# Softmax sums of the last head pair as products with a block of ones, and new instruction orders, in a gated attention kernel

### What does this kernel compute?

```python
def reference(x, W_K, W_Q, W_V, W_O, hidden_states, W1, b1, W2, b2):
    xn = _layernorm(x)
    k, q, v = (jnp.einsum('ihd,bpd->biph', w, xn) for w in (W_K, W_Q, W_V))
    scores = jnp.einsum('biph,biqh->biqp', k, q)
    attn = jax.nn.softmax(causal(scores) / np.sqrt(64), axis=-1)
    z = jnp.einsum('biph,biqp->biqh', v, attn)
    s = W_O applied to z of all heads
    g = _silu(relu(xn @ W1 + b1) @ W2 + b2)
    return x + s * g
```

### What was edited?

The sums of the last pair are products of a 64-column block of ones with the added probabilities (LS.0, LS.1) and with the masked probabilities of the last two slots (LS.2, LS.3), so that they stand on all partitions of a head; VectorE takes reciprocals of 256 columns of them (RL) and multiplies the outputs where they lie in PSUM (LZ). The additions A.7.4 and A.7.5, LL, LR and the copies LE are gone. The addition of the input moves to GpSimd (LQ), as does the last addition of the first half of the outputs; the second half leaves on ScalarE's DMA queue. The semaphore of the copies that repeat part of less_max is now three, one for each buffer. All lists have a new order; three of the five F steps are left out, and the gate (G) moves behind RR.6.

```diff
@@ ORDER @@
...
     "pe": [
...
-        "S.6.5 PV.6.0 PV.6.1 PV.6.2 PV.6.3 PV.6.4 PV.6.5 S.7.0 S.7.1 S.7.2 S.7.3 S.7.4 S.7.5 L.6 PV.7.0 PV.7.1 PV.7.2",
-        "PV.7.3 PV.7.4 O.0 O.1 O.2 O.3 O.4 O.5 LL.0 LL.1 LR.0 LR.1 PV.7.5 O.6 LO.0 LO.1",
...
+        "S.6.2 B.7.3 PV.4.4 PV.4.5 B.7.4 S.6.3 S.6.4 B.7.5 S.6.5 PV.5.0 PV.5.1 PV.5.2 PV.5.3 PV.5.4 PV.5.5 S.7.0 S.7.1",
+        "S.7.2 S.7.3 S.7.4 S.7.5 L.5 L.6 O.0 O.1 PV.6.0 PV.6.1 PV.6.2 PV.6.3 PV.6.4 PV.6.5 LS.0 LS.1 LS.2 LS.3 PV.7.0",
+        "PV.7.1 PV.7.2 PV.7.3 PV.7.4 PV.7.5 O.2 O.3 O.4 O.5 O.6 LO.0 LO.1",
...
     "dve": [
...
-        "B.7.4 B.7.5 RR.4 T.7 M.6.5 G M.7.0 M.7.1 M.7.2 M.7.3 M.7.4 RR.5 M.7.5 RR.6 A.7.4 A.7.5 LL.0 LL.1 LZ.0 LP LZ.1",
-        "LO.0 LO.1",
...
+        "M.6.4 M.6.5 T.7 M.7.0 M.7.1 RR.4 M.7.2 RR.5 M.7.3 M.7.4 M.7.5 RL.0 RR.6 G RL.1 LZ.0 LP LZ.1 LO.0 LO.1",
...
     "pool": [
...
-        "Z.3 A.6.5 A.7.1 A.7.2 A.7.3 Z.4 Z.5 Z.6",
...
+        "A.6.4 A.6.5 A.7.1 A.7.2 A.7.3 Z.4 Z.5 Z.6 LQ",
...
@@ -233,13 +232,13 @@
         b2_sb = consts_sb[:, BANK + STEP + FC:BANK + STEP + FC + 1]
         b2_neg = sb("b2_neg", [P, 1])
         ident = sb("ident", [P, P])
-        ones = sb("ones", [P, 32])
+        ones = sb("ones", [P, 64])
         part_max = [sb(f"part_max{i}", [P, 2, QT]) for i in (0, 1)]
 
 
         row_max = [sb(f"row_max{i}", [P, 2, QT, BLOCK]) for i in (0, 1)]
         turned = [sb(f"turned{i}", [P, 2, QT, BLOCK]) for i in (0, 1)]
-        recip_last = sb("recip_last", [P, 2 * QT])
+        recip_last = sb("recip_last", [P, OWN])
         z_last = sb("z_last", [P, OWN])
         warm = prob[:, 0, 0, :]
         stats = sb("stats", [P, TILES, 6])
@@ -324,7 +324,7 @@
         end = pairs[end_pair]
         spare = pairs[(end_pair + 1) % 3]
         finish = pairs[(end_pair + 2) % 3]
-        last_bank = [spare[:, 1, :], spare[:, 0, :]]
+        last_sums_bank = [spare[:, 1, :], spare[:, 0, :]]
 
         last_z = [z_ps, end[:, 1, :]]
 
@@ -336,9 +336,6 @@
                 return [(z_ps, STEP * j, OWN, j == TILES - 1)]
             first = [(last_z[0], STEP * j, HALF, STEP * (j + 1) == HALF)] if STEP * j < HALF else []
             return first + [(last_z[1], max(STEP * j, HALF), OWN, j == TILES - 1)]
-
-        def last_columns(i):
-            return [(h, t) for h in (0, 1) for t in range(i * QT // 2, (i + 1) * QT // 2)]
 
         def bank_of(e):
             pair, half = entry[e]
@@ -412,11 +409,10 @@
                         sp.dma_start(recip_wide[p % 2][lo_half(h), :],
                                      recip_rows[p % 2][h:h + 1, :].to_broadcast([DH, OWN]))\
                           .then_inc(r_in[p % 2], 16)
-            for i in (0, 1):
-                sp.wait_ge(fin_chain, 2 * i + 2)
-                half = slice(i * HALF, (i + 1) * HALF)
-                sp.dma_start(out_t[:, half], sig[:, half]).then_inc(out_done, 16)
-            sp.wait_ge(out_done, 32)
+            sp.wait_ge(first_final, 1)
+            sp.dma_start(out_t[:, 0:HALF], z_last[:, 0:HALF]).then_inc(out_done, 16)
+            sp.wait_ge(out_done, 16)
+            sp.wait_ge(last_out_done, 16)
 
         @block.gpsimd
         def _(pool):
@@ -480,6 +476,16 @@
                     pool.wait_ge(r_in[p % 2], 32 * (p // 2 + 1))
                     pool.wait_ge(z_out, p + 1)
                     nc.gpsimd.tensor_tensor(z[:, p, :], z[:, p, :], recip_wide[p % 2], ALU.mult).then_inc(z_done, 1)
+                if e[0] == "LQ":
+
+                    pool.wait_ge(late_in, 32)
+                    pool.wait_ge(most_gated, 1)
+                    nc.gpsimd.tensor_tensor(xq_sb[:, :], xq_sb[:, :], sig[:, :], ALU.add).then_inc(most_added, 1)
+
+            pool.wait_ge(fin_chain, 1)
+            pool.wait_ge(most_added, 1)
+            nc.gpsimd.tensor_tensor(z_last[:, 0:HALF], z_last[:, 0:HALF], xq_sb[:, 0:HALF], ALU.add)\
+                .then_inc(first_final, 1)
 
         @block.tensor
         def _(pe):
@@ -649,7 +655,7 @@
                     claim(e)
                     pe.wait_ge(summing, (p + 1) * SUMS)
                     for k in range(4):
-                        last = mm(bank_of(e)[k * 32:(k + 1) * 32, 0:HALF], ones[:, :],
+                        last = mm(bank_of(e)[k * 32:(k + 1) * 32, 0:HALF], ones[:, 0:32],
                                   acc[p % 2][:, k // 2, (k % 2) * (OWN // 2):(k % 2 + 1) * (OWN // 2)],
                                   start=True, stop=True)
                     last.then_inc(sums_full, 1)
@@ -671,26 +677,29 @@
                     if p == LAST - 2:
                         last.then_inc(most_summed, 1)
 
-                if e[0] == "LL":
-
-                    i = e[1]
-                    pe.wait_ge(summing, LAST * SUMS + (SUMS if i else SUMS_AFTER[FIRST_HALF_SLOTS - 1]))
-                    pe.wait_ge(sums_free, LAST)
-                    pe.wait_ge(max_free, PAIRS * NB)
-                    pe.wait_ge(exp_done, PAIRS * NS)
-                    for n, (h, t) in enumerate(last_columns(i)):
-                        last = mm(last_bank[i][:, n:n + 1], acc[LAST % 2][:, h, t * P:(t + 1) * P], ones[:, 0:1],
-                                  start=True, stop=True)
-                    last.then_inc(last_sums, 1)
-                if e[0] == "LR":
-
-                    i = e[1]
-                    pe.wait_ge(last_recip, i + 1)
-                    for n, (h, t) in enumerate(last_columns(i)):
-                        last = mm(last_bank[i][lo_half(h), (t % (QT // 2)) * P:(t % (QT // 2) + 1) * P],
-                                  recip_last[:, i * QT + n:i * QT + n + 1].to_broadcast([P, DH]),
-                                  ident[:, :], start=True, stop=True)
-                    last.then_inc(spread, 1)
+                if e[0] == "LS":
+
+                    n = e[1]
+                    out = last_sums_bank[min(n, 1)]
+                    if n == 0:
+                        pe.wait_ge(summing, LAST * SUMS + SUMS_AFTER[FIRST_HALF_SLOTS - 1])
+                        pe.wait_ge(sums_free, LAST)
+                        pe.wait_ge(max_free, PAIRS * NB)
+                        pe.wait_ge(exp_done, PAIRS * NS)
+                    if n < 2:
+                        for h in (0, 1):
+                            last = mm(out[lo_half(h), 0:HALF], ones[:, :], acc[LAST % 2][:, h, n * HALF:(n + 1) * HALF],
+                                      start=True, stop=n == 0)
+                    else:
+                        slot = LAST * NS + FIRST_HALF_SLOTS + n - 2
+                        pe.wait_ge(masked, slot + 1)
+                        for j, col in SLOTS[FIRST_HALF_SLOTS + n - 2][0]:
+                            for h in (0, 1):
+                                last = mm(out[lo_half(h), STEP * j - HALF:HALF], ones[:, :],
+                                          prob[:, slot % RING, h, col:col + queries_of(j)],
+                                          start=False, stop=j == TILES - 1)
+                    if n in (0, 3):
+                        last.then_inc(last_sums, 1)
                 if e[0] == "LO":
                     i = e[1]
                     pe.wait_ge(z_last_done, i + 1)
@@ -810,10 +819,9 @@
                     if (p + 1) * OWN > CHUNKS * 3 * CHUNK:
                         act.wait_ge(w1_lo_done, 1)
                     copy(z[:, p, :], z_ps[:, :]).then_inc(z_out, 1)
-                if e[0] == "LE":
-                    i = e[1]
-                    act.wait_ge(pv_done, LAST * NS + (NS if i else FIRST_HALF_SLOTS))
-                    copy(z_last[:, i * HALF:(i + 1) * HALF], last_z[i][:, 0:HALF]).then_inc(z_last_out, 1)
+
+            act.wait_ge(fin_chain, 3)
+            act.dma_start(out_t[:, HALF:OWN], z_last[:, HALF:OWN]).then_inc(last_out_done, 16)
 
         @block.vector
         def _(dve):
@@ -930,52 +938,42 @@
                         last = nc.vector.scalar_tensor_tensor(out=cut, in0=cut, scalar=HIGHEST, in1=seen,
                                                               op0=ALU.min, op1=ALU.mult)
                     last.then_inc(masked, 1)
-                if e[0] == "A":
-
-                    _, p, s = e
-                    a, slot = acc[p % 2], p * NS + s
-                    dve.wait_ge(masked, slot + 1)
-                    for i, (j, col) in enumerate(SLOTS[s][0]):
-                        q0 = STEP * j
-                        dve.wait_ge(summing, p * SUMS + SUMS_AFTER[s - 1] + i)
-                        nc.vector.tensor_tensor(a[:, :, q0:OWN], a[:, :, q0:OWN],
-                                                prob[:, slot % RING, :, col:col + queries_of(j)], ALU.add)\
-                            .then_inc(summing, 1)
                 if e[0] == "RR":
                     p = e[1]
                     dve.wait_ge(sums_in, 16 * (p + 1))
                     nc.vector.reciprocal(recip[:, :], recip[:, :]).then_inc(recip_done, 1)
-                if e[0] == "LL":
+                if e[0] == "RL":
                     i = e[1]
```

(44 more changed lines are left out.)

### What does the profiler show before the change?

One profiled execution on the slowest core, in us unless ns is written; L12 is line 12 of the kernel. 1 busy time (PEld: TensorE's weight loads), 2 busy tenths in 40 slices (PEclk: granted clock), 3 DMA queues, 4 the chain that ended last, 5 costly groups with the idle time before them and its releaser, 6 DMA issues.

```text
span 152.3 us, 3275 instructions; the slowest of 8 cores (151.2 to 152.3 us)
## 1 busy us (share of the span) xinstructions
PE 145.6 (96%) x1180; PEld 103.9 (68%) x1180; DVE 107.0 (70%) x287; ACT 99.2 (65%) x191; POOL 89.7 (59%) x87
## 2 busy tenths in 40 slices
PE   6699999999999999999999999999999999999991
PEld 4486887478558648856888585878676575975580
DVE  1765988368999999857885929597775549832564
ACT  3389964997668537858977798947686636941010
POOL 7258000006828896058712699998999699699230
PEclk9999999999999999999999999999999999999998
DMA  4898000000000000000100011010001100212202
GB/s 103 209 292 319 16 4 2 2 18 0 4 6 13 4 0 15 4 0 17 58 17 11 0 28 60 21 55 19 5 0 44 49 1 1 72 22 70 72 0 69
DMA packets 6523, 6.49 MB, mean 43 GB/s; under 512 B 3020, under 2 KB 4588, under 8 KB 6508
## 3 DMA queue, kind: packets, MB, share of 16 engines
q1 hardware_dynamic: 6220, 6.03, 13.7%
q10 hardware_dynamic: 288, 0.26, 0.6%
HBM read 5.41 MB, written 0.29 MB: 37 GB/s over the span
## 4 chain that ended last, share of the span: by engine, by line
PE 89%; ACT 4%; DMA 2%; DVE 2%; issue 1%; DVEq 0%
PE z_ps L642 20%; PE pair L618 19%; PE pair L601 9%; PE pair L628 6%; PE pair L497 5%; PE pair L506 4%; PE pair L502 4%; PE pair L664 4%; PE pair L566 3%; PE pair L652 3%; PE pair L567 3%; PE pair L568 2%; DMA tokens<-x 2%; PE pair L642 2%; ACT less_max L703 1%; PE pair L682 1%
## 5 line engine op out<-in xcount | busy, mean ns | idle before, releaser
L474 POOL TENSOR_TENSOR acc<-acc,prob 128x768 f32<-128x768 f32 (+5 forms) x44 | 52.7, 1199 | 11.8 <-DVE prob L930 7.4
L784 ACT ACTIVATE prob<-pair 128x896 f32<-128x896 f32 (+4 forms) x48 | 36.9, 814 | 11.6 <-PE pair L628 10.6
L642 PE MATMUL z_ps<-prob,vals 128*64 128x256 f32 (+7 forms) x240 | 32.1, 405 | 0.0
L912 DVE TENSOR_REDUCE part_max<-pair 128x2 f32<-128x1024 f32 x16 | 19.4, 1220 | 9.6 <-PE pair L601 9.4
L642 PEld LDWEIGHTS z_ps<-prob,vals 128*64 128x64 f32 x240 | 15.4, 136 | 14.6 <-issue 9.5
L905 DVE CUSTOM_DVE_ANT_0 pair<-pair,consts_sb,part_max 128x256 f32<-128x256 f32 (+1 forms) x32 | 18.3, 623 | 9.1 <-PE pair L601 8.1
L703 ACT ACTIVATE less_max<-turned 4x128 fp32r<-4x128 f32 x64 | 19.6, 307 | 5.9 <-DVE turned L985 5.1
L467 POOL COPY acc<-prob 128x128 f32<-128x128 f32 x8 | 2.3, 289 | 34.9 <-DVE prob L930 33.5
L618 PE MATMUL pair<-q_hi,k_hi 64*128 64x448 f32 (+7 forms) x128 | 21.0, 313 | 0.3 <-ACT gate L770 0.2
L618 PE MATMUL pair<-q_hi,k_lo 64*128 64x448 f32 (+7 forms) x128 | 20.9, 311 | 0.0
L618 PE MATMUL pair<-q_lo,k_hi 64*128 64x448 f32 (+7 forms) x128 | 20.9, 310 | 0.0
(11 more groups left out here) (103 smaller groups left out, 252.4 us busy)
## 6 DMA issues: line engine op xcount, KB each, us to landing
tokens<-recip_rows SPq DMA_DIRECT2D x14, 128.0 KB, 2.9
early<-wqkv SPq DMA_DIRECT2D x3, 384.0 KB, 8.7
wo_sb<-wo SPq DMA_DIRECT2D x1, 512.0 KB, 8.9
less_max<-less_max SPq DMA_DIRECT2D x8, 51.0 KB
tokens<-x ACTq DMA_DIRECT2D x2, 128.0 KB, 4.1
tokens<-x SPq DMA_DIRECT2D x2, 128.0 KB, 3.7
early<-w SPq DMA_DIRECT2D x1, 256.0 KB, 6.4
early<-wqkv SPq DMA_DIRECT2D x1, 256.0 KB, 6.6
```

What stands on the lines that cost most here:

```text
L474: nc.gpsimd.tensor_tensor(a[:, :, q0:OWN], a[:, :, q0:OWN], prob[:, slot % RING, :, col:col + queries_of(j)], ALU.add)\
L642: last = mm(bank[lo_half(h), q0 % bank_queries(p):q0 % bank_queries(p) + q1 - q0], vals[(p // 2) % 2][:, j, (p % 2) * P + h * DH:(p % 2) * ...
L784: nc.scalar.activation(prob[:, slot % RING, :, 0:width], pair_of(e)[:, :, 0:width], ACT.Exp)\
L912: last = nc.vector.tensor_reduce(out=part_max[p % 2][:, :, t], in_=banks[:, :, 0:width], axis=AX_X, op=ALU.max)
```

### How fast was the old version?

| | |
|---|---|
| median of 3 runs | 154.98 us |
| the profiled execution's own time | 154.32 us |
| its span, slowest core | 152.3 us |
| TensorE busy | 145.6 us (96%), 1180 matmuls |
| VectorE busy | 107.0 us (70%) |
| ScalarE busy | 99.2 us (65%) |
| GpSimd busy | 89.7 us (59%) |

### What was predicted before the run?

TensorE was taken to bound the end: 154.5 - 0.8 (sums) - 0.5 (fillers) + 0.7 (wait), with 0.3 less for the final chain, gives 153.6 us. With possible order costs, 153.8 us was predicted, 8 in 10 between 152.0 and 156.0.

### What happened to the run time?

Change in run time: -0.58%.

The kernel takes 153.86 us in the median of 13 runs (153.18 to 155.08), against 155.03 us before. The ratio is 0.9942, with a 95% interval from 0.9916 to 0.9968: about 0.9 us less, clear of the noise and within 2%. (The median of before also holds runs in which a die was disturbed; the ratio leaves them out.)

What follows compares the result with a forecast made beforehand.

Steps and rivals of the forecast that it cites:

- first step: Late stretch: TensorE is busy 15.00 of 15 us, so only its work that goes or its new waits move the end.
- The new sums, estimated at 2.0 us for 2.75 us: Last pair on TensorE: new sums of 2.0 us replace one-column sums and spreading products of 2.75 us, saving 0.8 us.
- The filler products, 0.5 us saved: TensorE: three of five filler pairs go, at most 0.9 us, of which 0.5 us is kept as saving.
- The sums of pair 6 asked for too early, 0.7 us lost: Pair 6's sums are asked for some 4 us sooner, while GpSimd added until 131.3 us: 0.7 us of TensorE wait.
- The reciprocals on VectorE hidden: Two reciprocals, about 1.7 us each, and the gate's 3.35 us lie under TensorE's work, so TensorE hardly waits.
- The shorter final chain, 0.3 us: End of the kernel: a shorter final chain takes 0.3 us less.
- The new order may cost a little elsewhere: Outside the summed terms, the new order may cost a little; no separate size given.
- The way to a slower kernel, reciprocals queued behind a DMA wait of VectorE: GpSimd doesn't get ahead, reciprocals queue: TensorE waits 3 us more, 156.8 us; slower by over 2% had chance 0.12.

### Why was the prediction right in its time, and which steps missed?

The forecast was 153.8 us, no change beyond 2%, and 153.86 us was measured. Its first step, that the end belongs to TensorE and that only its work and its waits count, held, and so did the price of the new sums. The rest of the sum came out by misses that cancelled, and that is luck.

**The main cause of the measured gain** is that TensorE needs 1.7 us less from the first scores to the last matmul: 118.8 us before, 117.15 us on the five of eight cores that wait for nothing late in the changed kernel. Two parts make it up.

The new orders bring 0.6 us. With them and the old sums, and two projections moved into a gap, the same stretch took 118.2 us on the two cores without a late wait. Without the moved projections every core had one further wait of 0.7 us, and with that taken off the mean of all eight is 118.3 us. Of the 0.6 us, 0.2 us is a wait of the first scores for ScalarE, which all eight cores had before and none has in the new order:

```profile
PE pair L618 <- ACT gate L770: 0.2, 1, 0.2
```

The rest is spread: added up from start to start, the scores take 0.3 us less, the maxima and the projections of keys, queries and values another 0.3 us less, and the output projections, which the new list cuts in two, 0.2 us more. Which neighbours in the list do this was not tried.

The new sums bring the other 1.1 us, down to 117.15 us. The sums with their spreading take 2.70 us before and 1.99 us after, which is 0.7 us. Another 0.3 us lies in the products with the values: in the mean of the cores they take 33.5 to 33.6 us in the kernel before and in the three runs with only the new sums or only the new orders, where the last of these steps, PV.7.5, stands apart from the others, and 33.2 us in the changed kernel, where all stand together. The last 0.1 us is in the last projections.

That VectorE, with two long reciprocals more, doesn't eat this gain rests on a third part of the change, the additions that went to GpSimd. With them back on VectorE the stretch took 117.9 us, because the last product waited for VectorE's scaling.

A head that is 0.4 us longer, 0.2 us of late waits in the mean of the cores and 0.2 us of tail leave 0.9 us in the mean span, 151.6 to 150.7 us.

Neither sums nor orders show the gain alone. The new sums in the old order took 154.07 us, ratio 0.9978 (0.9937 to 1.0018), with 118.6 us in that stretch: they cut the output projections in two there, which took 5.55 us for 5.25. The new orders with the old sums took 154.84 us, ratio 1.0006 (0.9977 to 1.0034): without the new sums between the values of the last two pairs, every core waited 0.7 us for a bank.

**The new sums, estimated at 2.0 us for 2.75 us.** Right: 1.99 us for 2.70.

**The filler products, 0.5 us saved.** This step failed. Three of the five F steps, products whose results are not used, went, and the first scores started 0.4 us later, at 29.84 us instead of 29.42 in the mean. Two things make this up. The first projection starts at 9.64 and not 9.30 us. It starts late in all six kernels with the new lists (9.5 to 9.6 us) and in neither with the old ones, so it comes with the lists, which have two F steps ahead of it where the old list had one, and an unused product, D.3, right in front of it; which of these does it was not tried. And on six cores TensorE then waits 0.2 to 1.2 us at its first maxima for VectorE's low part of the queries, where it did not wait before. From the first projection to those maxima two of the fillers went: the two cores without this wait take 3.9 us where the kernel before took 4.2, but the mean of all is 4.4. Filler work in front of a wait came back as waiting.

**The sums of pair 6 asked for too early, 0.7 us lost.** This step failed too. The prediction let GpSimd keep its old pace, with pair 6 added at 131.3 us. In the changed kernel GpSimd had it at 129.27 us, and TensorE ran the sums of pairs 5 and 6 from 129.14 us on with no wait that the view of waits shows. The first row is GpSimd's start on pair 6 in the kernel before, the others are from the changed kernel:

```profile
120.26 0.29 POOL L467 COPY acc<-prob 128x128 f32<-128x128 f32 x1 [1.33 <-PE pair L652]
...
118.27 0.29 POOL L463 COPY acc<-prob 128x128 f32<-128x128 f32 x1
...
125.48 3.79 POOL L470 TENSOR_TENSOR acc<-acc,prob 128x512 f32<-128x512 f32 x4
...
129.14 1.07 PE L658 MATMUL pair<-acc,ones 128*32 128x256 f32 x16
```

Before, GpSimd stood still for 1.33 us until TensorE's sum of pair 4, at 119.45 us, freed its buffer. In the new list that sum runs at 107.30 us, and GpSimd starts pair 6 at once, 2.0 us earlier. Where an engine seems to be late for lack of speed, look first at what it waits for.

**What was left out is the wait that did arise.** O.6, the output projection of pair 6, waits 0.6 us on the two slowest cores for reciprocals that go through DRAM. They come about when they came before (GpSimd's scaling with them starts at 144.99 us, before at 144.86), but TensorE is now there 1.1 us earlier, at 145.70 us. Two runs that started those trips earlier removed that wait and made another: 154.32 us, with 1.4 us of waiting for the maxima on the slowest core, and 158.37 us, with 1.7 us for the repeated columns. So the wait is shown, and its price to the kernel stays open.

**The reciprocals on VectorE hidden.** Right in size (1.76 and 1.75 us for an estimated 1.7) and in that they lie under TensorE's work, thanks to the additions on GpSimd: with them back on VectorE the last product waited 0.4 to 0.9 us on seven cores. The kernel then took 153.91 us, ratio 0.9953, which can't be told from the change's 0.9942, since its tail was shorter by 0.4 us.

**The shorter final chain, 0.3 us.** Missed: from the last matmul to the end of the span it is 3.54 us instead of 3.38. With the last additions and both stores back at their old places it was 3.18 us, so it is their move that lengthens it.

**"The new order may cost a little elsewhere".** It brought 0.6 us between the first scores and the last matmul instead.

**The way to a slower kernel, reciprocals queued behind a DMA wait of VectorE.** It did not come. VectorE waited 4.6 us for such a transfer ahead of the last pair's masks on the slowest core, but TensorE had other work and did not wait for it.

### What carries over to other kernels?

When one engine is busy all the time, add up the stretches between landmarks that all cores share (first scores, last matmul, end) before and after; that finds gains and losses which a comparison of totals hides. A step taken out of a list also takes away the cover that it gave to a wait behind it, so an ablation has to put something of like length in its place. Before steps move, follow every serial chain of small DMAs that feeds the end, here three round trips on one queue, and keep slack for the slowest of them. When the engine that sets the time gets faster, such a chain turns into a wait without getting any longer itself.

### What did the runs show of the hardware?

A wait of TensorE near the end can cost more than its length, and the length alone does not tell when. The two clearest cases are in the run with the new orders, the old sums and two projections in a gap. On one core 2.17 us of waiting came with a granted clock of 0.50 to the end, and four matmul records that take 1.13 us took 2.08. From 125 to 140 us, ahead of this wait, TensorE had been busy for 15.00 of 15 us at 1.00. On the slowest core of that run a wait of only 0.81 us, right behind 1.84 us of one-column products, was followed by a granted clock of 0.50 between 147 and 150 us, and the 16 records of the spreading took 1.73 us instead of 1.14. On another core of it a wait of 0.70 us left the clock at 1.00, and so did the 0.61 us of the changed kernel. In the second run with earlier round trips the clock fell behind waits of 1.74 and 1.52 us on two cores, and stayed at 1.00 behind 1.82 and 1.63 us on two others. By the Trainium skill ("TensorE: Matmul & The Clock Gate", the section "What's actually happening") the halved clock is the default state and activity releases it; the two levels in these rows agree with that.

The same store of 4 KB to DRAM took from 1.4 to 3.2 us, on one core in one execution. That spread is three times the 0.6 us that the last projection waited for those transfers; what makes it was not tried.
